# Eighty VectorE instructions issued without a wait on the one before

**Trace summary.** How to read it: one execution, slowest core, us unless ns; L and a number is a source line. 1 busy time by engine, 2 the same in 40 slices (tenths; PEclk the granted TensorE clock), 3 DMA queues, 4 the chain that set the end, 5 groups by cost and what they waited for, 6 DMA issues and landing times.

```text
span 2084.2 us, 13517 instructions; the slowest of 8 cores (2062.6 to 2084.2 us)
## 1 busy us (share of the span) xinstructions
PE 1012.7 (49%) x3834; PEld 335.9 (16%) x3834; DVE 1314.4 (63%) x1413; ACT 503.2 (24%) x517; POOL 173.4 (8%) x249
## 2 busy tenths in 40 slices
PE   3485899994322222222222222222222235959999
PEld 1042244441100000000000000000000001313343
DVE  2702311136599899898998998998989986032111
ACT  3112200022223322332333333223223231121000
POOL 0010011110000000000000000000000000200111
PEclk9587699996655555555555555555555555977999
DMA  9054066650112121122122121221221120813896
GB/s 214 1 51 41 1 61 61 61 53 0 70 57 85 51 80 57 63 73 80 51 61 69 57 85 51 77 59 56 77 83 51 57 26 1 77 14 49 113 115 98
DMA packets 159255, 129.68 MB, mean 62 GB/s; under 512 B 142304, under 2 KB 142560, under 8 KB 155088
## 3 DMA queue, kind: packets, MB, share of 16 engines
q0 software_dynamic: 151536, 110.33, 29.4%
q1 hardware_dynamic: 7648, 18.50, 2.8%
HBM read 155.09 MB, written 8.46 MB: 78 GB/s over the span
## 4 chain that ended last, share of the span: by engine, by line
DVE 51%; PE 26%; issue 12%; DMA 5%; ACT 4%; DVEq 1%; SPq 1%; POOL 0%; ACTq 0%; POOLq 0%
DVE U L720 32%; PE pb L535 11%; DVE U L714 9%; PE pb L539 5%; PE pb L374 4%; DVE xln L332 2%; DMA ubufB<-Bf_T 2%; DVE xln L329 2%; DVE U L733 1%; ACT mpool L669 1%; DMA wbufB<-A_lhsT 1%; DMA x<-x_fm 1%; PE pb L542 1%; ACT sqr L271 1%; DVEq L62 1%
## 5 line engine op out<-in xcount | busy, mean ns | idle before, releaser
L739 PE MATMUL pb<-U,identS 128*128 128x512 bf16 x256 | 149.6, 585 | 826.9 <-DVE U L733 826.9
L720 DVE TENSOR_TENSOR_SCAN U<-U 128x1152 bf16<-128x1152 bf16 x171 | 437.4, 2558 | 18.4 <-DVE U L714 0.9
L706 ACT ACTIVATE U<-mpool,acols 128x1152 bf16<-128x1152 f32 x171 | 213.9, 1254 | 442.4 <-DVE U L720 442.0
L547 DVE SCALAR_TENSOR_TENSOR x<-pb,x 128x512 f32<-128x512 f32 (+1 forms) x80 | 48.9, 611 | 350.3 <-PE pb L542 350.3
L720 DVE TENSOR_TENSOR_SCAN U<-wbufD,U 128x1152 bf16<-128x1152 bf16 x85 | 217.4, 2558 | 9.1 <-DVE U L714 0.5
L739 PEld LDWEIGHTS pb<-U,identS 128*128 128x128 bf16 x256 | 26.7, 104 | 1045.2 <-issue 1045.2
L714 DVE TENSOR_TENSOR U<-U,vecs 128x1152 bf16<-128x1152 bf16 x256 | 192.4, 751 | 0.8
L742 PE MATMUL pb<-U,identS 128*128 128x512 bf16 x256 | 161.7, 632 | 0.0
L706 ACT ACTIVATE wbufD<-mpool,acols 128x1152 bf16<-128x1152 f32 x85 | 106.6, 1255 | 219.5 <-DVE U L720 219.2
L535 PE MATMUL pb<-xln,wbufC 128*128 128x512 bf16 (+1 forms) x640 | 129.9, 358 | 6.4 <-DVE U L508 4.4
L535 PE MATMUL pb<-xln,wbufD 128*128 128x512 bf16 (+1 forms) x640 | 124.5, 347 | 4.2 <-DMA ubufB<-Bf_T 4.2
(11 more groups left out here) (99 smaller groups left out, 1142.4 us busy)
## 6 DMA issues: line engine op xcount, KB each, us to landing
vecs<-rowsD POOLq DMA_DIRECT2D x32, 1152.0 KB, 6.0
xbr<-rowsD POOLq DMA_DIRECT2D x64, 288.0 KB, 3.7
sqr<-rowsD POOLq DMA_DIRECT2D x64, 288.0 KB, 5.9
x<-x_fm SPq DMA_DIRECT2D x8, 1152.0 KB, 19.2
wbufC<-W_T POOLq DMA_DIRECT2D x16, 512.0 KB, 8.6
wbufD<-W_T POOLq DMA_DIRECT2D x16, 512.0 KB, 8.6
out_fm<-x SPq DMA_DIRECT2D x16, 512.0 KB, 3.0
wbufA<-A_lhsT POOLq DMA_DIRECT2D x8, 512.0 KB, 7.3
```

The lines of the kernel that those rows point to most:

```text
L547: e.scalar_tensor_tensor(xt(j, c0, n), bank[:, 0:n], 0.5, xt(j, c0, n), ALU.mult, ALU.add), sem="vres_" + tag, nowait=True)
L706: E.op("scalar", lambda e, k=k, ni=ni, dab=dab, pi=pi: e.activation(dab, deltaf[:, pi * TW:(pi + 1) * TW], AF.Exp, scale=acols[:, k * NST ...
L720: E.op("vector", lambda e, dab=dab: e.tensor_tensor_scan(U[:, _hh:_hh + TW], dab, U[:, _bu:_bu + TW], 0.0, ALU.mult, ALU.add), sem="vh")
L739: E.op("tensor", lambda e, woff=woff, ni=ni, b0=b0: e.matmul(b0[:, 0:512], ident[:], U[:, woff:woff + 512], start=(ni == 0), stop=(ni == N ...
```

**Timings so far.**

- time, median of 2 runs: 2088.94 us (2088.49 to 2089.38)
- the profiled execution's own time: 2085.71 us
- its span (slowest core, core 4): 2084.2 us
- spans of the other cores: 2062.6 to 2081.6 us
- VectorE (DVE) busy: 1314.4 us, 63%
- TensorE (PE) matmuls busy: 1012.7 us, 49%
- ScalarE (ACT) busy: 503.2 us, 24%
- chain that ended last, by engine: DVE 51%, PE 26%, issue 12%, DMA 5%, ACT 4%
- in that chain: weight strip `ubufB<-Bf_T` by DMA: 2%

**Reference program.**

```python
def _L0_ffn_ref(x, A, B, W, bias):            # TOPK = 4 of 64 experts
    vecs = jnp.einsum('arh,bsh->bsar', A, x)
    arrows = jnp.linalg.norm(vecs, axis=-1)
    _, idx = jax.lax.top_k(arrows, TOPK)
    routes = jax.nn.one_hot(idx, arrows.shape[-1], dtype=x.dtype).sum(-2) / TOPK
    v = jnp.einsum('bsa,bsar->bsr', routes, vecs)
    delta = jnp.einsum('bsa,ajr,bsr->bsj', routes, B, v)
    return jnp.einsum('bsh,jh->bsj', x, W) + bias + delta

x = x + 0.5 * _L0_ffn_ref(_layernorm(x), ...)
x = x + _L0_attn_ref(_layernorm(x), ...)      # projection, softplus, scan over the tokens
x = x + 0.5 * _L0_ffn_ref(_layernorm(x), ...)
```

**Patch.** Eighty VectorE instructions of one core's program get `nowait=True`: in `ln_pass` the copies of the sums out of PSUM, one scaling, and the copies of the spread rows; in the routing every maximum, threshold copy and comparison but the first of each loop; in the projection of `_mamba` the second copy of each chunk. No instruction is added, removed or moved.

```diff
         for ci, (c0, n) in enumerate(tch):
             E.op("vector", lambda e, ci=ci, c0=c0, n=n: e.tensor_copy(
-                lnr[0:1, c0:c0 + n], pb[2 + ci][0:1, 0:n]))
+                lnr[0:1, c0:c0 + n], pb[2 + ci][0:1, 0:n]), nowait=(ci >= 1))
             E.op("vector", lambda e, ci=ci, c0=c0, n=n: e.tensor_copy(
-                lnr[0:1, TW + c0:TW + c0 + n], pb[5 + ci][0:1, 0:n]), sem="vps_" + tag)
+                lnr[0:1, TW + c0:TW + c0 + n], pb[5 + ci][0:1, 0:n]), sem="vps_" + tag,
+                nowait=True)
...
         E.op("vector", lambda e: e.tensor_scalar_mul(mur, mur, 1.0 / D))
-        E.op("vector", lambda e: e.tensor_scalar_mul(varr, varr, 1.0 / D), sem="vr1_" + tag)
+        E.op("vector", lambda e: e.tensor_scalar_mul(varr, varr, 1.0 / D), sem="vr1_" + tag,
+             nowait=True)
...
             E.op("vector", lambda e, ci=ci, c0=c0, n=n: e.tensor_copy(
-                rstd_rep[:, c0:c0 + n], pb[2 + ci][:, 0:n]))
+                rstd_rep[:, c0:c0 + n], pb[2 + ci][:, 0:n]), nowait=True)
             E.op("vector", lambda e, ci=ci, c0=c0, n=n: e.tensor_copy(
-                mur_rep[:, c0:c0 + n], pb[5 + ci][:, 0:n]), sem="vrp_" + tag)
+                mur_rep[:, c0:c0 + n], pb[5 + ci][:, 0:n]), sem="vrp_" + tag,
+                nowait=True)
...
-        for ti in range(t0i, t0i + tiles):
+        for i, ti in enumerate(range(t0i, t0i + tiles)):
             E.op("vector", lambda e, ti=ti: e.max(
-                max8[:, ti * 8:(ti + 1) * 8], arrT[:, ti * NEXP:(ti + 1) * NEXP]))
-        for ti in range(t0i, t0i + tiles):
+                max8[:, ti * 8:(ti + 1) * 8], arrT[:, ti * NEXP:(ti + 1) * NEXP]),
+                nowait=(i >= 1))
+        for i, ti in enumerate(range(t0i, t0i + tiles)):
             E.op("vector", lambda e, ti=ti: e.tensor_copy(
-                thr[:, ti:ti + 1], max8[:, ti * 8 + 3:ti * 8 + 4]))
-        for ti in range(t0i, t0i + tiles):
+                thr[:, ti:ti + 1], max8[:, ti * 8 + 3:ti * 8 + 4]),
+                nowait=(i >= 1))
+        for i, ti in enumerate(range(t0i, t0i + tiles)):
             E.op("vector", lambda e, ti=ti: e.tensor_scalar(
                 routes[:, ti * NEXP:(ti + 1) * NEXP], arrT[:, ti * NEXP:(ti + 1) * NEXP],
-                thr[:, ti:ti + 1], 0.25, ALU.is_ge, ALU.mult), sem="vro_" + tag)
+                thr[:, ti:ti + 1], 0.25, ALU.is_ge, ALU.mult), sem="vro_" + tag,
+                nowait=(i >= 1))
...
             E.op("vector", lambda e, c0=c0, n=n: e.tensor_copy(xz_b[0:32, c0:c0 + n],
-                                                               pb[1][0:32, 0:n]), sem="vxz")
+                                                               pb[1][0:32, 0:n]), sem="vxz",
+                 nowait=True)
```

**Forecast.** The prediction took VectorE to bound the kernel where the change acts, with TensorE idle for its last result. 77 waits at 0.10 us, about 8 us or 0.4%, came off 2089 us, giving 2081 us, range 2075 to 2089.

**Outcome.** Run time went down by 0.81%.

The changed kernel took 2067.72 us (median of 11 runs), the kernel before 2085.18 us (median of 10 beside them). The ratio is 0.9919, with a 95% interval of 0.9902 to 0.9937: 17 us faster, between 13 and 20. Some executions of any of these kernels fall in a slower state, with some of the cores at a lower clock; the medians hold them, ratios and intervals leave them out, so a ratio differs a little from that of two medians. The profiled execution took 2070.3 us, its slowest core had a span of 2068.8 us (before 2084.2 us), and all cores had 2050.0 to 2068.8 us (before 2062.6 to 2084.2 us). The granted TensorE clock was 0.654 to 0.658 of full speed on the eight cores, before 0.653 to 0.657.

A forecast was written before the change was run, and what follows sets the result against it.

The forecast's parts named there:

- That the change is faster, and by less than 2%: Whole kernel: 2081 us forecast from 2089; chance 0.98 of within 2%, 0.01 each of faster or slower by over 2%.
- That the freed stretches lie on the path that sets the end: Layernorm, routing and projection: nearly all of the about 8 us saved lies on that path, because these stretches are serial.
- The count, 77 of 80 that matter: Instructions losing the wait: 32 in three layernorms, 45 in two routings, 3 in the projection; three of the 80 give nothing.
- The price, 0.10 us each: VectorE waits on its own previous instruction: 0.10 us each, read from idle time before scan products, 105 ns against 3.
- The three copies that I had left out: First statistics-row copies of line 324 in the layernorms: they also wait for TensorE, which ends later, so give nothing.
- the 2089 us I started from: Whole kernel before the change: the time from which the forecast subtracted 8 us.
- That nothing but the waits would change: Whole kernel: instruction durations stay, later stages shift earlier as they are, and the scan phase is untouched.
- The weight strips, which might have cost 14 us more: Weight strips asked for at other moments on eight cores: their wait, about 42 us, grows by a third, giving about 2095.

**Why the prediction was half right.**

The main cause of the measured gain is that an instruction on VectorE which waits for the completion of the one directly before it starts about 0.20 us later than one that doesn't. 0.10 us of this is a visible gap behind the neighbour's end; the other 0.07 to 0.10 us is nearly all overlap with the neighbour's last part, which the wait forbids. For the nine maxima of a routing the time from start to start went from 0.331 to 0.126 us. With the waits of the 45 routing instructions alone taken out, the kernel took 2072.15 us (ratio 0.9958), 9 us less than before, and 248 such waits put in front of products of the scan phase cost 49.1 us there, 0.198 us each. The 77 waits that matter make about 14.4 us of the 17; about 1.5 us more came because the shifted projection kept the upper TensorE clock, and 0.35 us is a pause that went for an unknown reason.

- **That the change is faster, and by less than 2%: right.** The ratio is 0.9919 (0.9902 to 0.9937).
- **That the freed stretches lie on the path that sets the end: right.** TensorE waited for the last comparison of a routing for 9.31 us before and 4.48 us after, and the rest of the first feed-forward behind it kept its length (278.8 and 278.7 us). The stages in which the layernorm's sums are turned into factors, and the routings, have the same length on all eight cores to 0.1 us, so the saving reaches the slowest core whichever it is.
- **The count, 77 of 80 that matter: good enough.** The stages that the change touches lost 16.3 us; without the clock and the pause that is 14.4 us, 0.19 us for each of 77. The three copies that I had left out because they wait for TensorE do start 0.07 us earlier behind the instruction before them (2.01 us from start to start, 2.08 before), 0.2 us in all. With their waits kept, but on an older instruction, it is 2.08 us again: here the wait instruction itself is what costs.
- **The price, 0.10 us each: wrong, and it is the step that failed.** The sum was 77 waits at 0.10 us; it measured 0.19 to 0.20 us. I had taken it from the idle time before two products of the scan phase, 105 ns with a wait and 3 ns without. Idle time can't be negative. An instruction that starts before its neighbour has ended counts as 0, and the busy column, which counts a stretch once, does not show the overlap either. I took "3 ns" for "starts right at the end", and wrote that the durations would stay. They stayed nearly (a maximum 228 and 212 ns), but the starts moved together: 0.331 to 0.126 us from one maximum to the next. The kernel before showed it already: in its scan phase the product of line 733 starts at 580.03 us and lasts 0.69 us, to 580.72; the product of line 714, without a wait, starts at 580.63, 0.09 us before that. The sum with 77 times 0.20 us would have been 15 us, or 2074 us from the 2089 us I started from; the interval of the ratio makes that 2069 to 2076 us. The forecast of 2081 us lies 13 us above the measured time: 9 us of it is the saving, 8 us instead of 17, and 4 us is the start, two executions at 2089 us, where the ten beside the changed kernel, those two among them, have a median of 2085 us.
- **That nothing but the waits would change: not quite.** I expected the later stages to shift as they are. The projection did not: shifted, it kept TensorE at the upper clock level on all eight cores, where before seven had fallen to the lower one, and lost about 1.5 us more than its waits explain.
- **The weight strips, which might have cost 14 us more: did not occur.** No stage with weight transfers grew by more than 1.1 us in the profile. The last stage, the rest of the second feed-forward, which waits for them, moves by some us between executions of any of these kernels (228.8 to 233.6 us in the mean over cores), and that noise is as large as the smaller half of the change. This is why taking out the 35 waits of the layernorms and the projection alone, 7.1 us in its stages, gave an inconclusive ratio of 0.9982 (0.9954 to 1.001).
- **That the wait costs and not the wait instruction, which my price left open:** with the 80 wait instructions kept, but each for the sixth instruction before, the kernel took 2065.74 us (ratio 0.993, 0.9909 to 0.9952), like the kernel without them.

The Trainium skill has two places on this. The page "Perfetto Trace Analysis", section "DVE / Act Engine Instruction", says that the profiled time of such an instruction runs until its write is acknowledged, that the next one may begin its reads when the execution is over, before that, and that the semaphore becomes visible only after the acknowledgement. This case agrees: 0.212 us long and 0.126 us apart without a wait, 0.10 us of gap with one. The page "VectorE: DVE Perf Modes", section "The DRAIN you can't avoid", says that leaving out semaphores between chained operations saves nothing: eight copies took the same time with a semaphore after each as with one after the last. The runs here don't test that, since every instruction still updates its semaphore; what was left out is the wait on it. But the page's conclusion doesn't reach the wait: the copies of 512 elements stand 0.60 us apart without it and 0.78 us with it.

**What to carry to other kernels.**

Price a same-engine wait by the distance between starts, with and without it, never by the idle column, which stops at zero; a mean duration times a count that exceeds the busy time of the group shows the overlap. The wait costs much the same for an instruction of one element per partition as for one of 1152, 0.17 to 0.20 us, so it matters most in loops of tiny independent instructions on a serial path: there it was 58 to 77% of each step. Only waits between instructions that don't read each other's results can go: the first of each routing loop, behind the loop whose results it reads, keeps its wait here. Where order must be kept to something older, a wait on an instruction some places back is nearly free: 80 of them cost 1.1 us. And look at TensorE's clock stage by stage before calling it unchanged; the mean of the span hid 1.5 us.

**What was not expected of the hardware.**

- Without waits, copies of one element per partition that last 0.145 us each follow every 0.060 us, so by their records more than two of them are under way at once, and nine take 0.64 us.
- A wait that is already met shows as a record of 0.021 us and doesn't lengthen the step of instructions that are 0.126 us or more apart. Between the copies at 0.060 us it does: they go to about 0.10 us (nine in 0.97 us, (0.97 - 0.15) / 8).
- Durations fall slightly once the wait is gone: a maximum from 228 to 212 ns, a threshold copy from 154 to 145, a comparison from 241 to 234. With waits on the sixth instruction before, the threshold copy stays at 154. Why, the runs don't tell.
- Shorter stages ahead of it kept TensorE at the upper clock level through the last chunk of the projection: its last 16 matmuls took 1.07 us on the slowest core instead of 1.89. With the row waits in place the clock fell there on 18 of 24 cores, with them gone or met on none of 24.
